# GCN source rows fetched in part by one-hot products on TensorE in a four-layer graph network

### Which function is being tuned?

```python
h0 = relu(x @ W1 + b1); h0 = relu(h0 @ W2 + b2)
s, d = concat([src, loop]), concat([dst, loop])
norm_src = rsqrt(clip(segment_sum(ones, s), 1.0))
norm_dst = rsqrt(clip(segment_sum(ones, d), 1.0))
m = (h0 * norm_src[:, None])[s]
agg = segment_sum(m, d)
h1 = relu(agg * norm_dst[:, None] @ Wg + bg)
x = layernorm(x + h0 + h1)          # layer 0, GCN
# layer 1: spline convolution over edges; layer 2: attention over edges
# (segment softmax of source rows); layer 3: edge MLP with segment max
```

### What does the change do?

- GCN layer: 22 of the 125 columns of a round (6, 4, 4, 4, 4 by slot) are fetched by products of 0/1 marks with the node table, as in attention, and GpSimd gathers them no more. Four PSUM banks and a ring of two mark units (a unit is two columns) serve them.
- The factors of the 12 early columns are fetched by a second such picker (width 2, a ring of one unit, two banks) in place of the old marks, transposes, products and masked sum.
- Degree marks are made in 8 equal groups of a round in place of 5.
- The source digits are computed, transposed and stored in the phase ahead of the GCN layer. The encoder result h0 is read back from DRAM in the node phase behind it. The zero rows of `fill_rows`, 125 stores of 400 KB, are written in the attention layer in place of the GCN layer; `g.pen` is made in the spline layer.
- Attention's picker is rewritten in the same class, its sizes unchanged.

```diff
-GCN_GROUPS = (7, 7, 6, 6, 6)
-GCN_COLS = sum(GCN_GROUPS) * MINOR
+GCN_MARKS, GCN_GROUP = (2, 2, 2, 1, 1), 4
+GCN_COLS = sum(GCN_MARKS) * GCN_GROUP * MINOR
...
-UNITS = PICKED // PAIR
+GCN_PICKED, ATT_PICKED = (6, 4, 4, 4, 4), (6, 6, 6, 6, 6)
...
+class Picker:
+    def __init__(self, nc, stack, tag, marks, spots, per_loop, units, ring, width, halves, outs, digit=None):
+        m = Pools(nc, stack, f"{tag}_pick")
+        self.marks, self.spots, self.per_loop, self.units, self.ring = marks, spots, per_loop, units, ring
+        self.halves, self.outs, self.width = halves, outs, width
+        self.table = m.sb("table", [NP, BLOCKS, 2, width * LOW], F32R)
+        self.digit = m.sb("digit", [P, ring, 2, PAIR * P]) if digit is None else digit
+        self.hot = m.sb("hot", [P, ring, BLOCKS + 1, PAIR * P], F32R)
+        self.apart, self.made, self.picked, self.taken = (m.sem(n) for n in "apart made picked taken".split())
+        self.digit_in = m.sems("digit_in", ring)
+        self.pieces = PAIR * len(halves)
+    def part(self, k, width):
+        return self.table[:, :, k, 0:width * LOW].rearrange("p b (f l) -> p b l f", l=LOW)
+    def place(self, i, v):
+        n = i * len(self.units) + v
+        return v % self.ring, n, n - steps_back(v, self.ring, len(self.units))
+    def load(self, sp, i, v):
+        k, n, earlier = self.place(i, v)
+        wait(sp, self.made, earlier + 1)
+        at = bass.ds(i * self.per_loop + self.units[v], PAIR)
+        for d in range(2):
+            row = self.spots[d:d + 1, at, :].rearrange("d c e -> d (c e)")
+            sp.dma_start(self.digit[:, k, d, :], row.to_broadcast([P, PAIR * P])).then_inc(self.digit_in[k], 16)
+    def make(self, act, i, v):
+        k, n, earlier = self.place(i, v)
+        use = i * len(range(k, len(self.units), self.ring)) + v // self.ring
+        wait(act, self.digit_in[k], (use + 1) * 32)
+        wait(act, self.picked, (earlier + 1) * self.pieces)
+        for q in range(BLOCKS + 1):
+            act.activation(self.hot[:, k, q, :], self.digit[:, k, q // BLOCKS, :], ACT.Square,
+                           bias=self.marks.own[:, q:q + 1]).then_inc(self.apart, 1)
+        wait(act, self.apart, (n + 1) * (BLOCKS + 1))
+        act.activation(self.hot[:, k, :, :], self.hot[:, k, :, :], ACT.Relu, bias=1.0, scale=-4.0).then_inc(self.made, 1)
+    def piece(self, i, v, c, h):
+        at, total = v * self.pieces + c * len(self.halves) + h, len(self.units) * self.pieces
+        n = i * total + at
+        return self.outs[at % len(self.outs)], n, n - steps_back(at, len(self.outs), total)
+    def pick(self, pe, i, v):
+        k, n, _ = self.place(i, v)
+        wait(pe, self.made, n + 1)
+        for c in range(PAIR):
+            edges = slice(c * P, c * P + P)
             for h, of in enumerate(self.halves):
-                at, k = self.slot_of(b, c, h)
-                wait(pe, self.taken, i * total + at - steps_back(at, self.banks, total) + 1)
-                out = self.out[:, k, 0:(of.stop - of.start) * LOW]
-                pe.matmul(out, self.hot[0:NP, u, BLOCKS, edges],
-                          self.far[:, 0:of.stop - of.start, :].rearrange("p f l -> p (f l)"), start=True, stop=False)
+                region, _, earlier = self.piece(i, v, c, h)
+                wait(pe, self.taken, earlier + 1)
+                out = region[:, 0:(of.stop - of.start) * LOW]
+                pe.matmul(out, self.hot[0:NP, k, BLOCKS, edges],
+                          self.marks.far[:, 0:of.stop - of.start, :].rearrange("p f l -> p (f l)"),
+                          start=True, stop=False, skip_group_check=True)
                 for q in range(BLOCKS):
                     for s in range(2):
-                        ins = pe.matmul(out, self.hot[0:NP, u, q, edges],
+                        ins = pe.matmul(out, self.hot[0:NP, k, q, edges],
                                         self.table[:, q, s, of.start * LOW:of.stop * LOW], start=False,
-                                        stop=(q, s) == (BLOCKS - 1, 1))
+                                        stop=(q, s) == (BLOCKS - 1, 1), skip_group_check=True)
                 ins.then_inc(self.picked, 1)
 
-    def take(self, dve, rows, i, b, columns=range(0, 1000)):
-        total = SLOTS * 2 * PICKED
-        for c in range(PICKED):
-            if c not in columns:
-                continue
+    def take(self, dve, i, v, to, valid):
+        for c in range(PAIR):
             for h, of in enumerate(self.halves):
-                at, k = self.slot_of(b, c, h)
-                of = slice(of.start, min(of.stop, self.valid))
-                wait(dve, self.picked, i * total + at + 1)
-                dve.tensor_reduce(rows[:, b, T - PICKED + c, of], self.out[:, k, 0:(of.stop - of.start) * LOW].rearrange(
+                region, n, _ = self.piece(i, v, c, h)
+                of = slice(of.start, min(of.stop, valid))
+                wait(dve, self.picked, n + 1)
+                dve.tensor_reduce(to(c)[:, of], region[:, 0:(of.stop - of.start) * LOW].rearrange(
                     "p (f l) -> p f l", l=LOW), AX.X, ALU.max).then_inc(self.taken, 1)
 
-    def taken_by(self, i, b):
-        return (i * SLOTS + b + 1) * 2 * PICKED
-def source_digits(dve, chain, g, spots):
+    def taken_by(self, i, v):
+        return (i * len(self.units) + v + 1) * self.pieces
...
+def units_of(picked):
+    return tuple(b * PICKED + PICKED - q + u for b, q in enumerate(picked) for u in range(0, q, PAIR))
+def units_in(picked, b):
+    first = sum(picked[:b]) // PAIR
+    return range(first, first + picked[b] // PAIR)
...
+                if load:
+                    dve.wait_ge(loaded, 32)
...
+                sp.wait_ge(s["spots_sb"], 1)
+                sp.dma_start(g.digit_rows.rearrange("d (c p) e -> p (d c) e", p=NP),
+                             strips_t[:, 0:2 * PICKED, :]).then_inc(s["spots_out"], 16)
+                sp.dma_start(g.early_digits.rearrange("d (c p) e -> p (d c) e", p=NJ),
+                             strips_t[0:NJ, 2 * PICKED:, :]).then_inc(s["spots_out"], 16)
...
+                chain(source_digits(dve, chain, g, T - PICKED, (LOOPS * SLOTS, PICKED), spots[:, 0, :], spots[:, 1, :]))
+                source_digits(dve, chain, g, AT_EARLY, (LOOPS, EARLY), early_spots[:, 0, :],
+                              early_spots[:, 1, :]).then_inc(s["spots_ok"], 1)
...
+        marks = Marks(nc, stack, "gcn", D // 2)
+        unit = PAIR * P
+        digit = g.pen[:, 0:4 * unit].rearrange("p (r d n) -> p r d n", r=2, d=2)
+        early_digit = g.pen[:, 4 * unit:6 * unit].rearrange("p (r d n) -> p r d n", r=1, d=2)
+        work, cum = (g.pen[0:NP, n:n + NJ] for n in (6 * unit, 7 * unit))
+        p = Picker(nc, stack, "gcn", marks, g.digit_rows, SLOTS * PICKED, units_of(GCN_PICKED), 2, D,
+                   (slice(0, D // 2), slice(D // 2, D)), [out_ps[:, k, :] for k in range(4)], digit)
+        e = Picker(nc, stack, "gcn_early", marks, g.early_digits, EARLY, tuple(range(0, EARLY, PAIR)), 1, 2,
+                   (slice(0, 2),), [out_ps[:, k, :] for k in range(4, 6)], early_digit)
+        by_low = g.m0.rearrange("p (b l) f -> p b l f", l=LOW)
+        norm = g.norm_src[:, :].rearrange("p (b l f) -> p b l f", l=LOW, f=1)
+        each = [[(p, v) for v in units_in(GCN_PICKED, b)] for b in range(SLOTS)]
+        each[1] = [(e, 0), *each[1], (e, 1)]
+        each[2] = [(e, 2), *each[2], (e, 3)]
+        each[3] = [(e, 4), *each[3], (e, 5)]
+        awaited = [16 * (T - GCN_PICKED[b] - (EARLY if b == SLOTS - 1 else 0)) for b in range(SLOTS)]
...
-                @repeat(act, LOOPS)
-                def _(i):
+                for b in range(SLOTS):
+                    stage_ahead(act, g, idx, idx_ready, T, 0, b)
+                act.wait_ge(marks.own_ok, 1)
+                for of, v in each[0]:
+                    of.make(act, 0, v)
+                def slots(i, final=False):
                     for b in range(SLOTS):
-                        wait(act, gathered[b], i * (16 * (T - EARLY if b == SLOTS - 1 else T)))
-                        stage_ahead(act, g, idx, idx_ready, T, i, b)
-                    if isinstance(i, int):
-                        turn_spots()
-                        act.wait_ge(spots_out, 16)
-                    act.wait_ge(turned_ps, i + 1)
-                    for k in range(EARLY // LANES):
-                        last = act.activation(hot_high_t[:, k * LANES:(k + 1) * LANES, :],
-                                              turn_ps[:, k, :].rearrange("p (t e) -> p t e", e=P), ACT.Copy)
-                    last.then_inc(turned_sb, 1)
+                        if b + 1 < SLOTS:
+                            for of, v in each[b + 1]:
+                                of.make(act, i, v)
+                        elif not final:
+                            for of, v in each[0]:
+                                of.make(act, i + 1, v)
```

(148 more changed lines are left out.)

139 lines of the change are left out of this document (56 added, 83 removed).

### Where does the old version spend its time?

The page is one execution under the profiler, slowest core; times in us unless marked ns, Lnnn a source line. Parts: engine busy times, 40 slices in busy tenths (PEclk is TensorE's granted clock), DMA queues, the critical chain, the costliest instruction groups (busy, mean ns, idle before and its releaser), DMA issues. The chain is left out here.

```text
span 15818.3 us, 151696 instructions
## 1 busy us (share of the span) xinstructions
PE 6517.9 (41%) x34843; PEld 5648.1 (36%) x34843; DVE 8244.0 (52%) x27869; ACT 4198.6 (27%) x13295; POOL 11714.9 (74%) x12276
## 2 busy tenths in 40 slices
PE   8211111111200000000006999999836777777774
PEld 7211111111100000000006888888725555555553
DVE  8433333333366666767665666666524444444443
ACT  0000000000244444444433444444312222222221
POOL 5777777777577777777777777777677777777776
PEclk6555555555555555555558999999967666667666
DMA  1111111111244444444432222223212222222221
GB/s 36 41 44 46 44 44 41 44 45 44 82 130 129 131 129 131 129 130 130 129 106 56 65 63 65 65 63 66 58 46 67 66 65 67 65 66 67 64 66 40
DMA packets 717476, 1173.01 MB, mean 74 GB/s; under 512 B 241736, under 2 KB 448905, under 8 KB 716530
## 3 DMA queue, kind: packets, MB, share of 16 engines
q0 software_dynamic: 442288, 663.76, 17.6%
q1 hardware_dynamic: 274876, 506.44, 9.8%
HBM read 877.03 MB, written 292.27 MB: 74 GB/s over the span
## 5 line engine op out<-in xcount | busy, mean ns | idle before, releaser
L176 POOL DMA_INDIRECT spln_rows<-spline_rows,spln_idx x3125 | 2990.1, 957 | 1021.3 <-issue 951.0
L176 POOL DMA_INDIRECT edge_mlp_rows<-mlp_rows,edge_mlp_idx x3125 | 2953.9, 945 | 952.3 <-issue 952.3
L176 POOL DMA_INDIRECT gcn_rows<-node_rows,gcn_idx x2825 | 2680.5, 949 | 861.3 <-issue 860.6
L176 POOL DMA_INDIRECT attn_rows<-att_rows,attn_idx x2375 | 2291.2, 965 | 723.7 <-issue 723.7
L266 PE MATMUL attn_pick_out<-attn_pick_table,attn_pick_hot 125*128 125x400 f32 (+1 forms) x12000 | 2640.2, 363 | 0.0
L266 PEld LDWEIGHTS attn_pick_out<-attn_pick_table,attn_pick_hot 125*128 125x128 f32 x12000 | 2289.3, 193 | 102.4
L1166 DVE TENSOR_TENSOR_SCAN gcn_running<-g_keep,gcn_running,gcn_rows 128x25 f32<-128x25 f32 x4000 | 719.3, 258 | 2251.8 <-DMA gcn_rows<-node_rows,gcn_idx 2251.8
L608 PE MATMUL carry_ps<-g_ident,g_tail 128*32 128x128 f32 (+1 forms) x4 | 1.5, 384 | 3990.6 <-PEq L1270 3978.2
L709 PE MATMUL gcn_counts<-gcn_hot 128*128 128x100 bf16 x3200 | 323.4, 274 | 3038.1 <-DVE gcn_hot L697 3038.1
L608 PEld LDWEIGHTS carry_ps<-g_ident,g_tail 128*32 128x32 f32 (+1 forms) x4 | 0.5, 116 | 3991.7 <-issue 3991.7
L709 PEld LDWEIGHTS gcn_counts<-gcn_hot 128*128 128x128 bf16 x3200 | 294.4, 127 | 3064.1 <-DVE gcn_hot L697 3046.8
(11 more groups left out here) (328 smaller groups left out, 14444.8 us busy)
## 6 DMA issues: line engine op xcount, KB each, us to landing
attn_pick_digit<-digit_rows SPq DMA_DIRECT2D x750, 128.0 KB
run<-attn_running SPq DMA_DIRECT2D x125, 425.0 KB, 3.2
fill_rows<-gcn_zero_slot SPq DMA_DIRECT2D x125, 400.0 KB
run<-gcn_running SPq DMA_DIRECT2D x125, 400.0 KB
spln_rows<-spline_rows,spln_idx POOLq DMA_INDIRECT x3125, 2.8
run<-spln_running SPq DMA_DIRECT2D x125, 400.0 KB
edge_mlp_first_rows<-fill_rows SPq DMA_DIRECT2D x125, 400.0 KB, 4.2
edge_mlp_attr<-in_edge_attr SPq DMA_DIRECT2D x125, 400.0 KB, 4.9
```

The costliest lines, as they stand in the source:

```text
L176: pool.indirect_dma_start(rows[:, b, t, :], None, table, bass.IndirectOffsetOnAxis(ap=idx[:, b, t:t + 1], axis=0)).then_inc(gathered[b], 16)
```

### What were the times without the change?

| | |
|---|---|
| median of 3 runs | 15,837.54 us (15,837.16 to 15,856.29) |
| profiled execution | 15,820.04 us, span 15,818.3 us |
| GpSimd busy | 11,714.9 us (74%) |
| VectorE busy | 8,244.0 us (52%) |
| TensorE matmul / weight load busy | 6,517.9 us (41%) / 5,648.1 us (36%) |
| ScalarE busy | 4,198.6 us (27%) |
| first and last GCN gather start | 508.1 us, 4,048.3 us |

### What happened to the run time?

Run time went down by 4.1%.

The change made the kernel faster: 15,197.39 us median (15,187.9 to 15,205.85, 4 runs) against 15,839.8 us for the kernel before, run beside it (15,837.16 to 15,856.29). The ratio is 0.9593, 95% interval 0.9582 to 0.9605. That is 642 us by medians, and 15,818.3 - 15,186.2 = 632.1 us between the two profiled spans.

What follows compares the result with a forecast made beforehand. The prediction took the GCN layer to be bound by GpSimd issuing row gathers. It summed 690 - 120 - 15 = 555 us of gain, giving 15,280 us, range 15,150 to 15,460 us.

Steps and rivals of the forecast that it cites:

- the 690 us that 550 gathers are worth: GCN layer: 22 gathers fewer in each round, 550 in all, at 1.254 us each, save 690 us.
- a round of about 119 us, 120 us given back: GCN layer: chained engines make a round some 5 us longer than its gathers, so 120 us of the saving is lost.
- TensorE's own work: GCN layer: wide products 76 us a round; with counting and narrow products, 95 us.
- 24 us on top: GCN layer: TensorE's waits for VectorE's marks and 5.8 us of scans per slot stretch its 95 us to about 119 us.
- ScalarE was put at 56 us a round: GCN layer: ScalarE makes 17 units of marks a round at 3.3 us each, 56 us, below the gathers' 114 us.
- The 46 us given for VectorE before: GCN layer: VectorE's existing work in a round, 46 us, to which 25 us of reductions are added.
- Tables, strips and reload, perhaps 15 us: Extra cost of the new tables, strips and encoder reload: perhaps 15 us.
- The other side: GCN layer: clock stays at 0.52, TensorE needs about 177 us a round, end near 16,720 us; chance of slower 0.04.

### Why was the prediction right, and which terms missed?

The prediction said 15,280 us, 15,150 to 15,460 us; the kernel takes 15,197.39 us. What sets the GCN layer, and the 690 us that 550 gathers are worth, were right. The 120 us taken off again was not, and the 15 us for extras was too small: the traces add up as 690 us, less 11 us given back inside the layer and 47 us in the rest of the kernel, 632 us, and not as 690 - 120 - 15 = 555 us.

**The main cause.** The GCN layer is as long as its number of gathers times GpSimd's issue time. The change takes 22 of 113 out of each of 25 rounds, 550 in all. The trace after shows 2,275 gathers at 1.258 us (1.254 us before), every idle moment of GpSimd "issue", and a layer 679.2 us shorter. With the 22 columns gathered again and all else left as changed, the kernel took 15,856.43 us, 1.0021 of the kernel before (interval 1.0011 to 1.0031). The 22 columns are worth 1.0021 - 0.9593 = 4.3% of 15,820 us, 677 us.

GpSimd's issue time hardly changed although TensorE, VectorE and ScalarE all got busier and other queues moved more (DMA share 0.16 to 0.33). The median instruction is 944 ns in every stage but the spline (946 ns), though a row is 128 bytes in the GCN layer and 1,152 bytes in the spline. The Trainium skill, page "Perfetto Trace Analysis", section "DMA Instruction — SWDGE (GPSIMD)", says that the profiler's end of such an instruction is when its descriptors have been written, not when the data has moved; the trace agrees, as the landing of a GCN gather took 3.6 us (median) after the change and 2.3 us before with the same 944 ns.

**The step that missed: "a round of about 119 us, 120 us given back".** The prediction had the engines behind the products need more than the gathers' 114 us. They need less, but barely. With 25 more columns of a round neither gathered nor picked, so that GpSimd no longer sets the pace, a round took 112.5 us; the 91 gathers of the changed kernel need 114.4 us. Nothing of the 690 us was given back inside the layer but 11 us. The step was off in two terms that cancelled in part:

- *TensorE's own work, "95 us".* It is 469.50 / 500 x 114.4 = 107.4 us. Here are its weight loads in the kernel after, 1,500 to 2,000 us: busy us, mean ns, idle us before them.

```profile
L275 PEld LDWEIGHTS gcn_out_ps<-gcn_pick_table,gcn_pick_hot 125*128 125x128 f32 x1536 | 304.1, 202 | 0.5
L275 PEld LDWEIGHTS gcn_out_ps<-gcn_early_pick_table,gcn_early_pick_hot 125*128 125x128 f32 x441 | 69.0, 238 | 0.0
L732 PEld LDWEIGHTS gcn_counts<-gcn_hot 128*128 128x128 bf16 x544 | 49.9, 118 | 1.4 <-issue 1.4
L270 PEld LDWEIGHTS gcn_out_ps<-gcn_marks_far,gcn_pick_hot 125*128 125x128 f32 x192 | 40.2, 209 | 29.3 <-DVE gcn_rows L287 18.7 <-issue 10.4
L270 PEld LDWEIGHTS gcn_out_ps<-gcn_marks_far,gcn_early_pick_hot 125*128 125x128 f32 x55 | 12.2, 222 | 7.1 <-issue 7.1
```

  The wide products, with 400 streaming columns, take (304.1 + 40.2) / 1,728 = 0.199 us each, 79 us a round; the prediction said 76. The 108 narrow ones, which stream 50 columns and not 400, take (69.0 + 12.2) / 496 = 0.164 us each, 18 us a round, and the 128 counting products 0.092 us each, 12 us. The prediction gave those two 19 us together. A narrow product isn't cheap in proportion to its columns, and part of them ran at the lower clock, as shown below.

- *Waiting, "24 us on top".* In the run that leaves out 25 columns TensorE is busy 479.49 of 500 us, 107.9 us of a round of 112.5 us, so it is about 5 us. In the changed kernel TensorE's waits for VectorE and ScalarE in that window are few: of the wide products' first matmuls, 16.2 us for VectorE's maxima and 9.3 us for the marks, in 500.

```profile
PEld gcn_out_ps L270 <- DVE gcn_rows L287: 18.7, 9, 6.2
PEld gcn_out_ps L270 <- issue: 17.5, 14, 2.3
PE gcn_out_ps L270 <- DVE gcn_rows L287: 16.2, 6, 5.8
...
PE gcn_out_ps L270 <- ACT gcn_pick_hot L253: 9.3, 5, 2.1
```

  The reason is in the order of the work. VectorE's scans of one slot, from the same trace (start us, us):

```profile
1638.79 5.77 DVE L1190 TENSOR_TENSOR_SCAN gcn_running<-g_keep,gcn_running,gcn_rows 128x25 f32<-128x25 f32 x32 [0.20 <-issue]
```

  Up to 1,644.5 us TensorE has counting products (3.18 us for 32, from 1,638.21) and the next slot's narrow products to do, for which banks are free, as the lines further down show. It stands still for 0.56 us, and that for ScalarE's marks. The prediction added scans and marks as if TensorE stood still in them.

**ScalarE and VectorE.** ScalarE was put at 56 us a round and takes 255.34 / 500 x 114.4 = 58.4 us. VectorE takes 308.07 / 500 x 114.4 = 70.5 us, so neither sets the pace, as forecast. The 46 us given for VectorE before were low; the window of before makes it 182.88 / 500 x 141.7 = 51.8 us.

**"Tables, strips and reload, perhaps 15 us".** Outside the GCN gathers the kernel is 47 us longer in the traces; with all columns gathered and the rest of the change kept it is 0.2% longer in all. Of the 47 us, 10.8 stand ahead of the first gather and 7.6 behind the GCN layer, and these are what the prediction had in mind. It left out the moved zero stores. The largest piece, 19.4 us, stands between attention's last gather and the edge MLP's first. With those stores put back in the GCN layer GpSimd's wait there fell from 55.6 to 13.9 us, and the GCN gathers still spanned 2,860.3 us. But 13.9 us is also less than the 36.0 us of the kernel before, which had the stores in the same place, so something else moves this wait too. The ratio of this kernel's time is 0.9576 (0.956 to 0.9592), which can't be told from the changed kernel's 0.9593 (0.9582 to 0.9605) with certainty, and how the stores slow attention is not shown.

**The other side, "the clock stays at 0.52".** It did not happen: the granted clock in the layer was 0.86 to 0.90, with TensorE busy 430 to 475 us of every 500. With no GCN column picked and the rest of the change kept, it was busy 119 us of 500 and the clock was 0.50. So it is the products for the picked columns that bring the clock up. It isn't at its full level all the time either. In the stretch below, TensorE has 32 counting products, then 0.56 us without work; the matmuls behind it are at the lower of the two levels, 1.2 and 2.4 GHz, and some 7 us later at the higher one again (start us, us, instruction):

```profile
1634.81 1.63 PE L275 MATMUL gcn_out_ps<-gcn_pick_table,gcn_pick_hot 125*128 125x400 f32 x8
1636.28 0.19 PE L270 MATMUL gcn_out_ps<-gcn_marks_far,gcn_early_pick_hot 125*128 125x50 f32 x1
1636.31 1.05 PE L275 MATMUL gcn_out_ps<-gcn_early_pick_table,gcn_early_pick_hot 125*128 125x50 f32 x8
...
1638.21 3.18 PE L732 MATMUL gcn_counts<-gcn_hot 128*128 128x100 bf16 x32
1641.95 0.29 PE L270 MATMUL gcn_out_ps<-gcn_marks_far,gcn_early_pick_hot 125*128 125x50 f32 x1 [0.56 <-ACT gcn_early_pick_hot L253]
1642.08 1.61 PE L275 MATMUL gcn_out_ps<-gcn_early_pick_table,gcn_early_pick_hot 125*128 125x50 f32 x8
1643.51 0.39 PE L270 MATMUL gcn_out_ps<-gcn_marks_far,gcn_early_pick_hot 125*128 125x50 f32 x1
1643.73 1.88 PE L275 MATMUL gcn_out_ps<-gcn_early_pick_table,gcn_early_pick_hot 125*128 125x50 f32 x8
1645.43 0.68 PE L270 MATMUL gcn_out_ps<-gcn_marks_far,gcn_pick_hot 125*128 125x400 f32 x1
1645.91 2.87 PE L275 MATMUL gcn_out_ps<-gcn_pick_table,gcn_pick_hot 125*128 125x400 f32 x8
```

Eight narrow products take 1.05 us ahead of the wait and 1.88 us behind it, eight wide ones 1.63 and 2.87 us. It doesn't take the wait: shortly before, the clock also fell without one. Three windows: behind the 32 counting products that start at 1,590.29 us and that the next products follow at once, and two in the middle of the 32 that start at 1,613.56 us (length, busy us of PE, PEclk, DMA share and GB/s):

```profile
1596.00:1600.00 4.00, 4.00 (x13) 0.50 0.36 115
...
1614.50:1615.00 0.50, 0.50 (x8) 1.00 0.00 0
...
1615.50:1616.00 0.50, 0.50 (x8) 0.50 0.14 16
```

TensorE is busy throughout in all three. From 1,561 to 1,700 us the clock fell three times, each time during or within a few us behind 32 counting products. Behind 16 of them and 2.06 us without work it stayed at 1.00 (1,681.7 to 1,689 us). Which property of the counting products brings it down, no run here tells.

**How near the edge it lies.** With 26 columns picked in place of 22 the kernel took 15,486.41 us, ratio 0.9793: about 310 us, 2% of the time, more than with 22 columns, although 100 gathers fewer are issued. TensorE was busy 479 of 500 us and GpSimd 328. A picked column costs 3.4 us of TensorE's pace (13.5 us a round for 4) and a gathered one 1.258 us of GpSimd's, so from 112.5 and 114.4 us with 22 columns the two meet between 22 and 23.

### What carries over to other kernels?

When work moves from the engine that sets the pace to an idle one, the gain is the count taken out times that engine's measured issue time, until the other engine's round is as long; sum all its instructions from rows, the small ones too, before adding waits. Waits between engines are to be counted only where the waiting engine has no other work with free buffers. Look also at what was moved out of the way: here stores that cost nothing in one stage went along with a longer tail of another.

### What did the runs show of the hardware?

- A product with 50 streaming columns took about 0.107 us at the full clock (18 in 1.93 us, from 1,636.28 to 1,638.21 us) against 0.18 us with 400 columns (9 in 1.65 us). The Trainium skill, page "TensorE: Matmul & The Clock Gate", section "LDWEIGHTS (loading the stationary operand)", puts a weight load at the number of its columns / 1.2 in ns, which gives an estimate of 107 ns for 128 columns; the trace agrees for the narrow products.
- GpSimd's indirect DMA kept its 1.25 to 1.26 us while the DMA share doubled from 0.16 to 0.33; its landing rose from 2.3 to 3.6 us (median) and GpSimd still waited for no other engine in the GCN layer.
